# Maxima of the GAT scores taken per node and spread with a 2x2 product, in a four-layer graph kernel

### Which function is being tuned?

```python
# x: (8, 1024, 128), adj: (8, 1024, 1024) int32
def gat(h, adj, W, b, a):                      # layer 1; layer 2 the same without b
    z = jnp.einsum('bnd,od->bno', h, W) + b
    s1 = jnp.einsum('bnd,d->bn', z, a[:128])   # score of a row node
    s2 = jnp.einsum('bnd,d->bn', z, a[128:])   # score of a column node
    e = leaky_relu(s1[:, :, None] + s2[:, None, :], negative_slope=0.2)
    e = jnp.where(adj > 0, e, -9e15)
    attention = softmax(e, axis=-1)
    return elu(jnp.einsum('bij,bjd->bid', attention, z))

x = layernorm(x + layer0(adj, x)); x = layernorm(x + gat(x, adj, ...))
x = layernorm(x + gat(x, adj, ...)); x = layernorm(x + attention(x, adj, ...))
```

### Which lines change?

For each GAT layer the two products that spread the column scores over all partitions and the two reductions over 1024 columns are removed. The per-node scores (`side`, 128 partitions x 8 tiles x 2) are made first; VectorE reduces them to a 128x2 tile, TensorE transposes it to 2x128, VectorE reduces that to two numbers and scales a 2x2 identity by them, and a product of a 2x128 tile of ones with it puts both maxima on all partitions. The product for `low` is kept, in two halves set between these steps. The last stage of a piece of side work (`list_rows`, "members c") is moved behind the first reduction. The projection of x no longer waits for a reduction to have read `high`.

```diff
--- before.py
+++ after.py
@@ -84,9 +84,11 @@
 FEED_PLACE = {0: 0, 1: 1, 2: 2, 3: 7}
 FEED = {0: (1, 2), 1: (1, 3), 2: (2, 0), 3: (2, 1)}
 SIDE = {"layer 0": [("keys", 1, 1)],
-        "gat 1": [("members", 1, 1)],
+        "gat 1": [("members a", 1, 1), ("members b", 1, 1)],
+        "gat 1 peaks": [("members c", 1, 1)],
         "gat 1 heads": [("keys", 1, 2), ("pool", 1, 0)],
-        "gat 2": [("members", 1, 2)],
+        "gat 2": [("members a", 1, 2), ("members b", 1, 2)],
+        "gat 2 peaks": [("members c", 1, 2)],
         "gat 2 heads": [("keys", 1, 3), ("pool", 1, 1)],
         "attention": [("pool", 1, 2)],
         "tile 2": [("pool a", 1, 3)],
@@ -249,6 +251,9 @@
         value_sum = sb("value_sum", [1, C + 1])
         n_nodes = sb("n_nodes", [1, 1])
         top_score = sb("top_score", [P, 2])
+        peak = sb("peak", [2, 1])
+        peak_diag = sb("peak_diag", [2, 2])
+        two_ones = sb("two_ones", [2, P])
         recip_diag = sb("recip_diag", [P, 2, P])
         neg_top = sb("neg_top", [P, 1])
         crest = sb("crest", [P, 1])
@@ -331,8 +336,10 @@
         x_normed = signal("x_normed", 4, ahead=1)
         x_normed2 = signal("x_normed2", 4)
         cols_psum = signal("cols_psum", 2)
-        col_row_psum = signal("col_row_psum", 2)
-        col_row_read = signal("col_row_read", 2)
+        tops_made = signal("tops_made", 2)
+        tops_turned = signal("tops_turned", 2)
+        peaks_ready = signal("peaks_ready", 2)
+        peaks_spread = signal("peaks_spread", 2)
         row_psum = signal("row_psum", 2)
         shifts_ready = signal("shifts_ready", 2)
         row_gain_ready = signal("row_gain_ready", 2)
@@ -886,16 +893,18 @@
 
                 for h in range(2):
                     pe.wait_ge(xt_ready.sem, xt_ready.at(b, 2 * layer + h + 1))
-                    last = nc.tensor.matmul(high[:, halves[h]], gat_srow[l][:, 1, :], xt[:, halves[h]],
-                                            start=True, stop=True)
-                col_row_psum.raised_by(last)
-                for half in halves:
-                    last = nc.tensor.matmul(low[:, half], gat_srow[l][:, 0, :], xt[:, half], start=True, stop=True)
-                row_psum.raised_by(last)
-                for t in range(T):
-                    last = nc.tensor.matmul(side[:, 2 * t:2 * t + 2], xt[:, t * P:(t + 1) * P],
-                                            gat_srow[l][:, :, 0], start=True, stop=True)
+                    for t in range(HALF * h, HALF * h + HALF):
+                        last = nc.tensor.matmul(side[:, 2 * t:2 * t + 2], xt[:, t * P:(t + 1) * P],
+                                                gat_srow[l][:, :, 0], start=True, stop=True)
                 cols_psum.raised_by(last)
+                nc.tensor.matmul(low[:, halves[0]], gat_srow[l][:, 0, :], xt[:, halves[0]], start=True, stop=True)
+                pe.wait_ge(tops_made.sem, tops_made.at(b, layer))
+                tops_turned.raised_by(nc.tensor.transpose(side[0:2, P:2 * P], top_score[:, :], ident[:, :]))
+                row_psum.raised_by(nc.tensor.matmul(low[:, halves[1]], gat_srow[l][:, 0, :], xt[:, halves[1]],
+                                                    start=True, stop=True))
+                pe.wait_ge(peaks_ready.sem, peaks_ready.at(b, layer))
+                peaks_spread.raised_by(nc.tensor.matmul(side[:, 2 * P:2 * P + 2], two_ones[:, :], peak_diag[:, :],
+                                                        start=True, stop=True))
 
                 if exists(b, 1, B, in_loop):
                     spare_maxed(b + 1, 1 if layer == 1 else 5)
@@ -906,7 +915,6 @@
                     last = nc.tensor.matmul(side[0:1, 512:512 + C], n_nodes[:, :], b1_row[:, :], start=False,
                                             stop=True)
                 sum_psum.raised_by(last)
-                pe.wait_ge(col_row_read.sem, col_row_read.at(b, layer))
                 if l == 0:
                     add_bias(high_t, 1)
                 z_psum.raised_by(project(high_t, w, range(HALF), l == 0))
@@ -1345,20 +1353,21 @@
                         max_pick(b + 1, q)
                 side_work(b, slot, f"gat {layer}", in_loop)
                 l = layer - 1
-
-
-
-                dve.wait_ge(col_row_psum.sem, col_row_psum.at(b, layer))
-                col_row_read.raised_by(nc.vector.tensor_reduce(top_score[:, 1:2], high, AX.X, ALU.max))
-                dve.wait_ge(row_psum.sem, row_psum.at(b, layer))
-                link(nc.vector.tensor_reduce(top_score[:, 0:1], low, AX.X, ALU.max))
-                link(nc.vector.tensor_scalar(neg_top[:, :], top_score[:, 1:2], -1.0, neg_score_bias[:, l:l + 1],
-                                             ALU.mult, ALU.add))
                 dve.wait_ge(cols_psum.sem, cols_psum.at(b, layer))
                 cols = side[:, 0:2 * T].rearrange("p (t h) -> p h t", h=2)
+                tops_made.raised_by(nc.vector.tensor_reduce(top_score[:, :], cols, AX.X, ALU.max))
+                side_work(b, slot, f"gat {layer} peaks", in_loop)
+                dve.wait_ge(tops_turned.sem, tops_turned.at(b, layer))
+                link(nc.vector.tensor_reduce(peak[:, :], side[0:2, P:2 * P], AX.X, ALU.max))
+                peaks_ready.raised_by(nc.vector.tensor_scalar(peak_diag[:, :], ident[0:2, 0:2], peak[:, 0:1], None,
+                                                              ALU.mult))
+                dve.wait_ge(peaks_spread.sem, peaks_spread.at(b, layer))
+                peaks = side[:, 2 * P:2 * P + 2]
+                link(nc.vector.tensor_scalar(neg_top[:, :], peaks[:, 1:2], -1.0, neg_score_bias[:, l:l + 1],
+                                             ALU.mult, ALU.add))
                 done(nc.vector.tensor_scalar(col_gap[:, :], cols[:, 1, :], score_bias[:, l:l + 1], neg_top[:, 0:1],
                                              ALU.add, ALU.add))
-                link(nc.vector.tensor_scalar(crest[:, :], top_score[:, 0:1], neg_top[:, 0:1], 0.0,
+                link(nc.vector.tensor_scalar(crest[:, :], peaks[:, 0:1], neg_top[:, 0:1], 0.0,
                                              ALU.subtract, ALU.max))
                 nc.vector.tensor_scalar(row_shift[:, :], crest[:, :], neg_top[:, 0:1], NEG_SLOPE - 1.0,
                                         ALU.add, ALU.mult)
@@ -1489,6 +1498,7 @@
                     nc.vector.tensor_copy(gat_arep[l][:, h, :], bc(gat_a[l][:, h:h + 1], [P, P]))
             nc.vector.tensor_copy(b1_rep, bc(b1_col[:, 0:1], [P, P])).then_inc(reps_ready, 1)
             nc.vector.memset(ones_bf[:, :], 1.0)
+            nc.vector.memset(two_ones[:, :], 1.0)
 
             for k in range(PARTS):
                 link(nc.vector.tensor_copy(bias_part, bias_in[:, :, :, :] if k == 0 else bias_rest))
```

### Where does the old version spend its time?

One profiled execution on the slowest core, in us unless ns is written; L12 is line 12 of the kernel. 1 busy time (PEld: TensorE's weight loads), 2 busy tenths in 40 slices (PEclk: granted clock), 3 DMA queues, 4 the chain that ended last, 5 costly groups with the idle time before them and its releaser, 6 DMA issues.

```text
span 2080.5 us, 29669 instructions
## 1 busy us (share of the span) xinstructions
PE 1669.3 (80%) x9093; PEld 1256.1 (60%) x9140; DVE 1430.1 (69%) x3501; ACT 1016.4 (49%) x1353; POOL 1600.6 (77%) x2313
## 2 busy tenths in 40 slices
PE   2757697988879598897979788797979878796877
PEld 1535476666657476565755577574766657464755
DVE  6767588657966488666877478766886489745631
ACT  3010464566545465567535655556644664552252
POOL 5888888888888888888888888888888888884000
PEclk9788899998999799998999889998999989997899
DMA  6321223343233332423332432333233432311010
GB/s 156 90 69 46 74 72 75 120 109 92 72 114 84 98 72 74 123 79 92 88 96 83 128 73 74 109 87 97 73 82 112 105 77 63 101 44 55 1 61 11
DMA packets 156253, 173.32 MB, mean 83 GB/s; under 512 B 104157, under 2 KB 121450, under 8 KB 156074
## 3 DMA queue, kind: packets, MB, share of 16 engines
q1 hardware_dynamic: 119594, 96.43, 17.1%
q0 software_dynamic: 36480, 74.78, 13.6%
HBM read 146.48 MB, written 4.19 MB: 72 GB/s over the span
## 4 chain that ended last, share of the span: by engine, by line
POOL 49%; PE 16%; DVE 12%; issue 11%; ACT 4%; DVEq 3%; another core or an unknown queue 2%; DMA 1%; SPq 1%; POOLq 0%; ACTq 0%
POOL gathered L521 37%; POOL pause L526 12%; PE spare L842 2%; PE big L1037 2%; DVEq L72 2%; DVE probs_t L1369 2%; DVE pooled L1243 2%; PE big L935 2%; PE big L944 2%; PE side L1053 1%; DVE keys L1143 1%; PE big L994 1%; PE big L879 1%; PE big L1070 1%
## 5 line engine op out<-in xcount | busy, mean ns | idle before, releaser
L521 POOL DMA_INDIRECT gathered<-in_x_dram,rows x1140 | 1208.6, 1060 | 252.5 <-issue 176.9
L526 POOL MEMSET pause<- 32x256 bf16 x1140 | 387.3, 340 | 45.5
L842 PE MATMUL spare<-hot,x_part 128*128 128x512 f32 x1312 | 342.6, 416 | 41.3 <-DVE hot L1290 39.3
L842 PEld LDWEIGHTS spare<-hot,x_part 128*128 128x128 f32 x1312 | 256.3, 200 | 103.8 <-issue 32.0
L1243 DVE TENSOR_REDUCE pooled<-gathered 128x128 f32<-128x2432 f32 (+2 forms) x56 | 229.0, 4089 | 77.6 <-DMA gathered<-in_x_dram,rows 75.0
L582 ACT ACTIVATE hot<-running,minus_count 128x2048 fp32r<-128x2048 bf16 x105 | 209.8, 1998 | 60.1 <-PE spare L842 60.1
L944 PEld LDWEIGHTS big<-values,probs_t 128*128 128x128 f32 x1792 | 213.7, 198 | 5.3
L944 PE MATMUL big<-values,probs_t 128*128 128x129 f32 x1792 | 216.6, 282 | 0.0
L585 ACT ACTIVATE hot<-hot,plus_one 128x2048 fp32r<-128x2048 f32 x105 | 210.3, 2003 | 3.4
L569 ACT CAST running<-spare 128x512 bf16<-128x512 f32 x92 | 53.9, 586 | 268.4 <-remote 204.7
L1290 DVE TENSOR_SCALAR hot<-running 128x2048 fp32r<-128x2048 bf16 x125 | 155.8, 1267 | 32.0 <-PE spare L842 19.3
(11 more groups left out here) (195 smaller groups left out, 2592.5 us busy)
## 6 DMA issues: line engine op xcount, KB each, us to landing
adj_in<-in_adj_dram SPq DMA_DIRECT2D x128, 512.0 KB, 3.8
gathered<-in_x_dram,rows POOLq DMA_INDIRECT x1140, 3.0
xs<-in_x_dram SPq DMA_DIRECT2D x8, 512.0 KB, 4.4
out_dram<-xs SPq DMA_DIRECT2D x8, 512.0 KB, 3.6
adj_t<-adj_bf SPq DMA_TRANSPOSE x64
packed_t<-group_bits SPq DMA_TRANSPOSE x28
w_sb<-in_L_gnn_W_dram SPq DMA_DIRECT2D x1, 128.0 KB
w_sb<-in_L_gnn_W_dram SPq DMA_DIRECT2D x2, 64.0 KB
```

Source lines behind the costliest of these rows:

```text
L521: (late_gathered if late else rows_gathered[t % RING]).raised_by(pool.indirect_dma_start(out=gathered[:, t % RING, k * C:(k + 1) * C], out ...
L526: last = nc.gpsimd.memset(pause[quarter:quarter + 32, k // (4 * PAUSED), :], 0.0)
L842: last = nc.tensor.matmul(pick_bank(b, q), x_parts[part][:, m, :], hot[c][:, m % per, :], start=(m == 0 and part == 0), stop=(m == T - 1 a ...
```

### How long did it take before?

| | before |
|---|---|
| median time of 3 runs | 2074.11 us (2074.06 to 2076.99) |
| profiled execution, own time | 2082.21 us |
| its span | 2080.5 us |
| TensorE busy | 1669.3 us (80%) |
| VectorE busy | 1430.1 us (69%) |
| ScalarE busy | 1016.4 us (49%) |
| GpSimd busy | 1600.6 us (77%) |
| mean granted TensorE clock | 0.916 |

### What was expected?

GpSimd's gathers were taken to set the pace up to about 1900 us, the score path the last graph; 2.8 us there plus 3 us of GpSimd's waits made 5.8 us, hence 2068.6 us, 8 in 10 within 2064.0 to 2073.5.

### Faster or slower?

The kernel now needs 0.51% more time.

The kernel with the change is slower: 2087.31 us (median of 11 runs, 2080.65 to 2093.85) against 2076.99 us for the kernel before in the same comparison (11 runs, 2072.65 to 2081.03), a ratio of 1.0051 with a 95% interval of 1.0036 to 1.0066.

What follows compares the result with a forecast made beforehand.

Steps and rivals of the forecast that it cites:

- its two savings: 2.8 us from neg_top in the last graph's two layers, 3 us from GpSimd's waits in the looped graphs; sum 5.8 us.
- The seven graphs: Looped graphs: VectorE saves about 1 to 2 us a graph, mostly swallowed by GpSimd; say 3 us of waits goes.
- The waits of GpSimd: Between 300 and 1900 us: 7.8 us for a pooled tile, 2.4 us for row lists; savings there give at most 10 us.
- The last graph: No gathers beside it, saving counts in full: neg_top at about 1962.1 instead of 1963.50, 1.4 us a layer, 2.8 us.
- The 2-column products: Last graph, layer start: eight small products brought forward, four able to overlap the wait for x; 2.0 us from 1957.46.
- not 1.1: Last graph, up to the turn's end: 0.3 us maximum, 0.5 left of the 0.94 row product half, 0.3 turn.
- The second maximum and the scaling: Last graph, after the turn: maximum of 128 on two partitions and 2x2 scaling, 0.6 us together.
- The rest of the row product and the spread: Last graph, last term before neg_top: 0.9 us on TensorE.
- The way to the other side: New round trips: TensorE idles, clock stays low, later projection delays values, about 1 us a layer, 2083 us; slower 0.08.

### Why was the prediction wrong?

The prediction was 2068.6 us, 5.5 us less than the 2074.11 us then measured for the kernel before (its two savings, 2.8 and 3 us, come to 5.8 us and 2068.3 us, so its sum is 0.3 us off). Measured were 2087.31 us against 2076.99 us, a ratio of 1.0051 (1.0036 to 1.0066), beyond its whole range of 2064.0 to 2073.5 us and on the side to which it gave 8%.

**The main cause.** The change took two long products out of the start of each GAT layer, put 2-column products and two handshakes with VectorE there (TensorE sends a value, waits for VectorE's answer, and goes on), and left the projection of x behind them. TensorE then spent more of each layer at half clock, and its own work there, the projection first, ran slow. In the two GAT layers of the seven graphs with side work the clock was at half for 161.7 us instead of 57.0 us, and these 14 layers took 709.2 us instead of 680.5 us. TensorE's total idle time in them did not grow (99.6 us, before 98.8 us); what grew is the time of its work, from 581.7 to 609.6 us. One layer shows it, the first GAT layer of the third graph. Its window before (start:end, us, busy us of PE, PEld, DVE, ACT and POOL with counts, granted clock, DMA share, GB/s):

```profile
737.80:786.10 48.30, 44.10 (x273) 36.64 (x271) 42.82 (x110) 30.66 (x38) 41.72 (x59) 0.96 0.33 76
```

and after:

```profile
735.00:786.20 51.20, 47.10 (x273) 38.06 (x271) 41.00 (x111) 30.71 (x38) 44.40 (x61) 0.87 0.28 73
```

TensorE is busy 3.0 us longer and VectorE 1.8 us shorter: VectorE's saving, which the change is about, came, but on the engine that did not set the layer's length. The timeline of TensorE in this layer, before:

```profile
739.14 1.98 PE L889 MATMUL big<-xt,gat_srow 128*128 128x512 f32 x4 [0.34 <-ACT xt L610]
740.96 1.88 PE L893 MATMUL big<-xt,gat_srow 128*128 128x512 f32 x4
742.68 1.84 PE L896 MATMUL side<-gat_srow,xt 128*128 128x2 f32 x16
...
745.85 2.05 PE L868 MATMUL big<-gat_wt,xt 128*128 128x128 f32 x16
```

and after the change, where it shows the lower clock:

```profile
738.31 1.44 PE L900 MATMUL big<-xt,gat_srow 128*128 128x512 f32 x2
741.04 0.37 PE L902 MATMUL side<-ident,top_score 128*2 128x128 f32 x1 [1.30 <-DVE top_score L1358]
741.21 1.92 PE L903 MATMUL big<-xt,gat_srow 128*128 128x512 f32 x2
743.05 0.58 PE L906 MATMUL side<-peak_diag,two_ones 2*128 2x2 f32 x2
743.57 1.01 PE L912 MATMUL side<-gat_wt,x_sum 128*1 128x128 f32 x4
...
745.98 3.57 PE L875 MATMUL big<-gat_wt,xt 128*128 128x128 f32 x16
```

The granted clock is full from 735.00 to 738.90 us and at half (0.50) from 738.96 to 749.20 us. It fell during the first half of the row product, right behind the 2-column products and ahead of the wait of 1.30 us; behind the wait the other half takes 1.92 us, and the projection 3.57 us where it took 2.05 us before. The wait is not VectorE's reduction itself, which takes 0.17 us: VectorE was still at the side work that stands ahead of it, and began the maximum 2.4 us after the 2-column products had ended.

```profile
740.32 0.42 DVE L1155 MAX8 top_members<-keys 128x8 f32<-128x96 f32 x2
740.81 0.17 DVE L1358 TENSOR_REDUCE top_score<-side 128x2 f32<-128x16 f32 x1
```

The Trainium skill, TensorE: Matmul & The Clock Gate, Part 1, says that the clock gate is throttled by default and that activity releases it, and names two states, 1.2 and 2.4 GHz. On the two levels the trace agrees, as all its clock entries are full or half; which of them is the default, no run here shows.

Four variants carry this cause. With the new maxima only in the first seven graphs, the kernel took 1.0034 of the time before (1.0019 to 1.0049). With the two removed 512-column products put back there as filler whose result nobody reads, it took 1.0010 (0.9998 to 1.0023), and low clock in the GAT layers was 86.9 us instead of 158.7 us. With the projection moved ahead of and between the handshakes instead, 1.0011 (0.9998 to 1.0024). And the kernel before, with TensorE made to wait until the shifts were made and nothing else altered, took 1.0152 (1.0134 to 1.0171), its projection 3.78 us in that same layer. The rival is that the new steps of VectorE and the hops cost the time themselves. Both kernels that came back still have them all, so it is excluded as the main cause in the seven graphs; a small share is not, as the 1.0034 was measured against other runs of the kernel before than the 1.0010 and 1.0011, and the intervals overlap between 1.0019 and 1.0024. Which part of TensorE's delay counts, the lower clock or the later projection, is not separated: the filler left the projection behind the handshakes and cut the low clock, the early projection kept 128.6 us of low clock, and both brought the time back. What lets the clock fall, the 2-column products or the waits, is open too: with the row product ahead of the 2-column products and none between the handshakes, low clock was 133.6 us instead of 161.7 us, and the kernel took 1.0058 (1.0038 to 1.0078).

**The seven graphs: VectorE saves 1 to 2 us a graph, GpSimd's pace swallows most of it, and 3 us of GpSimd's waits go.** This step failed, in its sign. VectorE was busy 27.1 us less over eight graphs, 3.4 us a graph, but GpSimd's waits for it stayed at 9.9 us (before 10.2 us), and with the new maxima in these graphs alone the kernel took 2083.00 us against 2075.77 us. The sum had no term for a loss of TensorE. The waits of GpSimd (7.8 and 2.4 us) bound what can be gained; what can be lost unseen is bounded by the slack of the compute chain, which the prediction did not read. It lies in layer 0, where a graph waits for its gathered tiles: 240.5 us before and 218.5 us after over seven graphs, so 22.0 us of the added 28.7 us went into it, and with 31.4 to 32.2 us in six of these graphs layer 0 had become nearly as short in each of them. Two chains of nearly the same length are a limit to gains and none to losses: in the kernel whose TensorE was held back, the GAT layers grew by 51.6 us and the time by about 31 us, and there GpSimd's waits for VectorE rose from 10.2 to 45.9 us.

**The last graph: neg_top, the first shift made from the maxima, comes 1.4 us sooner a layer, 2.8 us in all.** This step failed too: the path was right, its terms were too small. In the second GAT layer neg_top starts 9.86 us after the turn of x begins, where it was 7.93 us (1963.50 less 1955.57): 1.9 us later. The 2-column products took 3.58 us, not 2.0. The prediction sized them by a row of 1.84 us from 1962.00 us on, where the clock was full, and set them at the start of the layer, where it had been at half before the change (0.50 from 1955.60 to 1959.50 us) and where the long products took 2.99 us instead of 1.88 us. From the start of the first maximum to the end of the wait for its turn passed 2.12 us (1959.77 to 1961.89), not 1.1, because half of the row product (2.05 us at the lower clock) lay ahead of the turn. The second maximum and the scaling took 0.58 us, as counted. The rest of the row product and the spread took 1.65 us, not 0.9. The granted clock over the start of that layer was 0.54, before 0.79. Both layers of the last graph together took 80.3 us instead of 78.1 us; with the new maxima in that graph alone the kernel took 1.0023 of the time before (1.0009 to 1.0037). What share of the last graph's loss is the clock and what share the order of the products was not separated: adding filler or moving the projection there made those two layers 88.2 and 87.4 us, as both put work ahead of the turn or the spread on a path that nothing hides.

**The way to the other side: TensorE idles in the new round trips, the clock stays low and the later projection holds up values, 1 us a layer, 2083 us.** This came nearest to what happened, with its sign, and was left out of the sum; slower had a chance of 8%. The layers grew by 2.05 us, not 1, and TensorE's idle time, its first link, did not grow in total (98.8 to 99.6 us).

**What stays open.** The 14 layers grew by 28.7 us in the traces and 25.8 us of that was won back in the same two traces, in layer 0 (22.0 us) and in attention (3.8 us), yet the timed kernels differ by 10.3 us. By the two traces alone the seven graphs lost nothing: GpSimd's last gather ended at 1898.0 us with the change and at 1899.7 us before, and the last graph's first GAT layer started 1.7 us sooner. The last graph accounts for 2.2 us in the trace; how the rest falls in an execution without the profile is known by the parts only (1.0034 for seven graphs, 1.0023 for the last). With filler in the seven graphs the second GAT layers still took 354.9 us, against 342.1 us before, and the kernel stayed at 1.0010; that the slack held this is argued, not shown.

### What carries over to other kernels?

Where TensorE sets the length of a stage, cost a change by what TensorE does between its long products: replacing a 512-column product with tiny ones and a round trip to another engine can cost more than the product. Put independent TensorE work between the question and the answer of a handshake where the path has slack, and keep it off where nothing hides the path: the same early projection brought seven graphs back to 1.0011 and made the last one 9 us longer. When two chains are nearly balanced, measure the slack of both; a bound on the gain says nothing of the loss.

### What did the runs show of the hardware?

- A pause on TensorE cost more than itself: in the kernel before with TensorE held back, the wait of 2.2 us made the projection behind it 3.78 us instead of 2.05 us, and the GAT layers 3.7 us longer each (51.6 us over 14 layers, of which 22.3 us are idle time).
- Eight f32 products of 2 columns took 1.84 us at full clock and 3.58 us at half, next to 1.88 us for two f32 products of 512 columns at full clock. Their weight loads were busy for 1.75 and 3.49 us of it, so the number of columns is not what they cost.
